# Attention sinks stored between the key tiles: two score matmuls of 208 columns in place of four

## What was changed

The key buffer gets 16 places for sinks behind each tile of 128 keys. ScalarE copies the sinks there once for each group of heads. The two 64-key blocks and the third that a query block needs then lie in one run of 208 columns with the 16 sinks among them, so that one matmul takes all; the order of the rows of the split value tiles follows. The mask has the same gap, three patterns in one order, is cast to bf16, and is loaded on the GpSimd queue instead of the SyncE queue. Key DMAs write three pieces of 128 keys instead of one of 384.

```diff
-    d_msk = din("masks", [128, 608])
+    d_msk = din("masks", [128, 3 * SW])
...
-    k_c = [sb(f"k_c{i}", [128, 2, EXT], BF16, at) for i in range(2)]
+    k_c = [sb(f"k_c{i}", [128, 2, NT, 128 + NS], BF16, at) for i in range(2)]
...
-    msk = sb("msk", [128, 608], F32, at)
+    msk = sb("msk", [128, 3 * SW], BF16, at)
...
-            s.dma_start(out=msk[:], in_=d_msk).then_inc(s_tab, 16)
             s.dma_start(out=bo_pc[:], in_=d_bo).then_inc(s_tab, 16)
-            s.wait_ge(s_snk, 32)
+            s.wait_ge(s_snk, 48)
...
-                s.dma_start(out=v_lo[g % 2][0:64], in_=v_t[g % 2][0:64]).then_inc(s_vs[g % 2], 16)
-                s.dma_start(out=v_lo[g % 2][64:80], in_=snk).then_inc(s_vs[g % 2], 16)
-                s.dma_start(out=v_up[g % 2][16:80], in_=v_t[g % 2][64:128]).then_inc(s_vs[g % 2], 16)
-                s.dma_start(out=v_up[g % 2][0:16], in_=snk).then_inc(s_vs[g % 2], 16)
+                s.dma_start(out=v_lo[g % 2][16:80], in_=v_t[g % 2][0:64]).then_inc(s_vs[g % 2], 16)
+                s.dma_start(out=v_lo[g % 2][0:16], in_=snk).then_inc(s_vs[g % 2], 16)
+                s.dma_start(out=v_up[g % 2][0:64], in_=v_t[g % 2][64:128]).then_inc(s_vs[g % 2], 16)
+                s.dma_start(out=v_up[g % 2][64:80], in_=snk).then_inc(s_vs[g % 2], 16)
...
-                                dst = k_c[g % 2][row:row + 32, h // 2, off:off + ln]
+                                dst = k_c[g % 2][row:row + 32, h // 2, 3 * i - 6:3 * i - 3, 0:128]
+                                src = src.rearrange("p (b q) -> p b q", q=128)
...
             g.dma_start(out=snk_t[:], in_=d_snk_t).then_inc(s_snk, 16)
+            g.dma_start(out=msk[:], in_=d_msk).then_inc(s_snk, 16)
...
             def scores(j):
                 g, pp, qt = j // 16, j // 8 % 2, j % 8
-                c = j // 8
                 if j % 16 == 0:
+                    t.wait_ge(s_sk, 2 * (g + 1))
...
-                key = [k_c[g % 2][:, pp, (2 * qt + b) * 64:(2 * qt + b) * 64 + 192] for b in range(2)]
-                snk = snk_t[:, c * NS:(c + 1) * NS]
+                rows = k_c[g % 2][:, pp, :, :].rearrange("p t k -> p (t k)")
+                key = [rows[:, qt * 144 + 64 * b:qt * 144 + 64 * b + SW] for b in range(2)]
                 ps = ps_s[j % 2]
-                t.matmul(ps[:, 0:192], q[0], key[0], start=True, stop=True)
-                t.matmul(ps[:, 192:208], q[0], snk, start=True, stop=True)
-                t.matmul(ps[:, 208:224], q[1], snk, start=True, stop=True)
-                t.matmul(ps[:, 224:416], q[1], key[1], start=True, stop=True).then_inc(s_sc, 1)
+                t.matmul(ps[:, 0:SW], q[0], key[0], start=True, stop=True)
+                t.matmul(ps[:, SW:2 * SW], q[1], key[1], start=True, stop=True).then_inc(s_sc, 1)
...
-                m0 = 0 if qt == 0 else 208
-                m1 = 400 if qt == 7 else 192
+                m0 = 0 if qt == 0 else SW
+                m1 = 2 * SW if qt == 7 else SW
...
+            def place_sinks(g):
+                if g == 0:
+                    sc.wait_ge(s_snk, 48)
+                if g >= 2:
+                    sc.wait_ge(s_sc, 16 * (g - 1))
+                for pp in range(2):
+                    c = 2 * g + pp
+                    snk = snk_t[:, c * NS:(c + 1) * NS].rearrange("p (o s) -> p o s", o=1)
+                    sc.activation(k_c[g % 2][:, pp, :, 128:128 + NS], snk.broadcast_to([128, NT, NS]),
+                                  AF.Copy).then_inc(s_sk, 1)
...
                         first_features(kind, x, i)
+                        if kind == "k" and i == 0:
+                            place_sinks(x)
```

More of the change, by code:

```diff
@@ L306, in build_program @@
         s_snk = sem("s_snk")
+        s_sk = sem("s_sk")
         s_z = sem("s_z")
@@ L552, in _ @@
                         if j == 0:
-                            t.wait_ge(s_snk, 32)
+                            t.wait_ge(s_snk, 48)
                             t.wait_ge(s_z, 1)
@@ L680, in maxima @@
                 qt = j % 8
-                m0 = 0 if qt == 0 else 208
-                m1 = 400 if qt == 7 else 192
+                if j == 0:
+                    v.wait_ge(s_snk, 48)
+                m0 = 0 if qt == 0 else SW
+                m1 = 2 * SW if qt == 7 else SW
                 v.tensor_tensor_reduce(sm[j % 2][:, 0:SW], ps_s[j % 2][:, 0:SW], msk[:, m0:m0 + SW],
@@ L715, in _ @@
                         if not tables:
-                            v.wait_ge(s_tab, 80)
+                            v.wait_ge(s_tab, 64)
                             tables = True
@@ L826, in _ @@
                         if not tables:
-                            sc.wait_ge(s_tab, 80)
+                            sc.wait_ge(s_tab, 64)
                             tables = True
                         first_features(kind, x, i)
+                        if kind == "k" and i == 0:
+                            place_sinks(x)
                     elif kind == "g":
@@ L928, in _prep_inputs @@
             last[:, 128:192] = NEG
-        gap = np.zeros((64, NS), f)
-        masks = np.tile(np.concatenate([first, gap, mid, gap, last], axis=1), (2, 1))
+        gap = np.zeros((64, 64 + NS), f)
+        masks = np.tile(np.concatenate([np.concatenate([m[:, :64], gap, m[:, 128:]], axis=1)
+                                        for m in (first, mid, last)], axis=1), (2, 1))
         in_maps.append(dict(
```

## What the kernel has to compute

```python
s_band = jnp.einsum('bhnqd,bhnkd->bhnqk', Qb, Kband) * scale      # 3 * 64 keys per query block
s_band = jnp.where(mask, s_band, -jnp.inf)
s_sink = jnp.einsum('bhnqd,hsd->bhnqs', Qb, sinks) * scale        # 16 sinks per head
p = jax.nn.softmax(jnp.concatenate([s_sink, s_band], axis=-1), axis=-1)
O = jnp.einsum('bhnqs,hsd->bhnqd', p[..., :S], sinks) + jnp.einsum('bhnqk,bhnkd->bhnqd', p[..., S:], Vband)
y = O.reshape(B, nh, L, d).transpose(0, 2, 1, 3).reshape(B, L, nh * d)
...
s = y @ Wo.T + bo
g = _silu(_L0_ffn_ref(xn, L0_ffn_w_gate_up, L0_ffn_w_down))
x = x + s * g
```

## The kernel as it stood

| | |
|---|---|
| time, median of 3 runs (lowest to highest) | 1942.97 us (1939.36 to 1944.91) |
| the profiled execution's own time | 1943.71 us |
| its span on the slowest core (all cores) | 1942.2 us (1932.5 to 1942.2) |
| busy share of the span: TensorE matmuls, weight loads, VectorE, ScalarE, GpSimd | 98%, 51%, 27%, 20%, 7% |
| chain of work that ended last: TensorE, DMA | 96%, 2% |
| attention steps: from, to | 151.7 us, about 802 us |
| 16-column sink matmuls (two lines) | 2 x 128, mean 173 and 169 ns |
| 192-column key matmuls (two lines) | 2 x 128, mean 246 and 243 ns |
| mask and maximum on VectorE, 128x208 | 2 x 128, mean 373 ns on the first line |
| granted TensorE clock, mean over the span | 0.995 to 0.998 of full speed on the 8 cores |

### Profiler output for the unedited kernel

One profiled execution on the slowest core, in us unless ns is written; L12 is line 12 of the kernel. 1 busy time (PEld: TensorE's weight loads), 2 busy tenths in 40 slices (PEclk: granted clock), 3 DMA queues, 4 the chain that ended last, 5 costly groups with the idle time before them and its releaser, 6 DMA issues.

```text
span 1942.2 us, 28954 instructions; the slowest of 8 cores (1932.5 to 1942.2 us)
## 1 busy us (share of the span) xinstructions
PE 1905.2 (98%) x10768; PEld 988.5 (51%) x10768; DVE 521.1 (27%) x1530; ACT 387.9 (20%) x999; POOL 137.1 (7%) x263
## 2 busy tenths in 40 slices
PE   4999999999999999999999999999999999999999
PEld 3655556667565665444444444444444444444444
DVE  5445454645555554300001010101010010100101
ACT  2313344434434344400000000000000000000000
POOL 1000000000000000000000000000000000000000
PEclk8999999999999999999999999999999999999999
DMA  8753546463553745354444444444755565555651
GB/s 207 179 99 62 101 68 113 83 121 71 96 102 67 129 83 94 70 98 76 76 76 76 76 76 76 76 76 76 161 110 110 97 121 98 107 112 95 124 99 37
DMA packets 101991, 188.24 MB, mean 97 GB/s; under 512 B 44624, under 2 KB 54224, under 8 KB 100704
## 3 DMA queue, kind: packets, MB, share of 16 engines
q0 software_dynamic: 37184, 134.40, 42.0%
q1 hardware_dynamic: 62368, 47.81, 8.7%
q10 hardware_dynamic: 2304, 4.20, 0.6%
HBM read 294.53 MB, written 12.65 MB: 158 GB/s over the span
## 4 chain that ended last, share of the span: by engine, by line
PE 96%; DMA 2%; ACT 0%; DVE 0%; issue 0%; DVEq 0%; POOL 0%; ACTq 0%; SPq 0%; POOLq 0%
PE bank L471 58%; PE bank L574 23%; PE bank L584 6%; PE bank L464 6%; DMA w<-w_slots 1%; PE ps_t L500 1%; DMA u_tok<-u_ext 1%; PE ps_s L491 1%; PE ps_s L488 1%; PE ps_o L515 0%; PE ps_o L516 0%; PE ps_o L518 0%; PE ps_o L517 0%; PE ps_tr L533 0%; ACT xn_tok L748 0%
## 5 line engine op out<-in xcount | busy, mean ns | idle before, releaser
L471 PE MATMUL bank<-xn,w 128*128 128x512 bf16 (+1 forms) x5376 | 1138.2, 372 | 0.0
L471 PEld LDWEIGHTS bank<-xn,w 128*128 128x128 bf16 x5376 | 521.8, 98 | 572.7 <-issue 2.4
L574 PE MATMUL bank<-h_hi,w 128*128 128x512 bf16 x1312 | 288.4, 379 | 0.0
L436 POOL DMA_DIRECT2D w<-w_slots x252 | 133.1, 530 | 1759.2 <-PE bank L471 1103.0
L574 PEld LDWEIGHTS bank<-h_hi,w 128*128 128x128 bf16 x1312 | 128.4, 98 | 154.8
L670 DVE TENSOR_TENSOR h_hi<-tg,bank 128x512 bf16<-128x512 f32 x82 | 56.4, 688 | 511.5 <-PE bank L471 511.5
L574 PE MATMUL bank<-h_lo,w 128*128 128x512 bf16 x736 | 164.1, 379 | 0.0
L731 DVE SCALAR_TENSOR_TENSOR ob<-bank,bo_sb,tg 128x512 f32<-128x512 f32 x32 | 24.0, 751 | 504.0 <-PE bank L584 504.0
L777 ACT ACTIVATE tg<-bank 128x512 f32<-128x512 f32 x82 | 49.0, 597 | 506.4 <-PE bank L471 506.3
L848 ACT ACTIVATE tg<-bank 128x512 f32<-128x512 f32 x32 | 19.1, 597 | 533.4 <-PE bank L574 533.4
L464 PE MATMUL bank<-w,xn 128*128 128x256 bf16 x1008 | 118.3, 276 | 4.0 <-DMA w<-w_slots 4.0
(11 more groups left out here) (63 smaller groups left out, 970.1 us busy)
## 6 DMA issues: line engine op xcount, KB each, us to landing
w<-w_slots POOLq DMA_DIRECT2D x254, 512.0 KB, 5.6
u_tok<-u_ext SPq DMA_DIRECT2D x9, 1024.0 KB, 12.3
ut<-u_t SPq DMA_DIRECT2D x32, 256.0 KB, 5.4
out_t<-ob SPq DMA_DIRECT2D x32, 256.0 KB, 2.8
k_c<-xr SPq DMA_DIRECT2D x192, 24.0 KB, 2.1
q_pad<-xr SPq DMA_DIRECT2D x128, 32.0 KB, 2.8
o_scr<-o_buf ACTq DMA_DIRECT2D x16, 256.0 KB, 6.0
o_sb<-o_scr SPq DMA_DIRECT2D x4, 1024.0 KB, 15.1
```

The source lines that it names most:

```text
L436: g.dma_start(out=buffers[b][:], in_=d_w[i]).then_inc(s_w[b], 16)
L471: ins = t.matmul(p[:, 0:ln], w[:, kc * 128:(kc + 1) * 128], xn[:, kc, lo:lo + ln], start=(kc == 0), stop=(kc == 15))
L574: ins = t.matmul(pg[hf][:], w[:, ic * 128:(ic + 1) * 128], hid(s * 16 + ic)[:, hf * 512:(hf + 1) * 512], start=(s == 0 and ic == 0), stop= ...
```

## Forecast, written ahead of the run

The prediction took TensorE to bound the kernel in the 128 steps the change acts on. From 1943.0 us it took 4.6 us saved and added 0.5 us for the mask, giving 1938.9 us, range 1933 to 1944.

## Timing with the edit

The edit hardly moved the run time (-0.29%).

| | before | after |
|---|---|---|
| time, median of 9 runs | 1942.97 us | 1937.14 us |
| ratio of the times, with its 95% interval | | 0.9971 [0.9962, 0.9980] |
| span on the slowest core (all cores) of the profiled execution | 1942.2 us (1932.5 to 1942.2) | 1935.4 us (1926.3 to 1935.4) |
| first to last score matmul (core 0 before, core 1 after) | 648.0 us | 643.2 us |
| TensorE matmuls, all | 10,768 | 10,512 |

The kernel became faster by 0.29%, with an interval from 0.20% to 0.38%; the predicted time was 1938.9 us.

The account below looks back on a forecast made before the run.

Parts of the forecast that it names:

- the overhead of two short matmuls: In each of 128 steps, the cost beyond streamed columns that goes: four matmuls take 0.22 us before, 0.184 us after.
- TensorE bounds the stretch without a gap: In the 128 steps, only TensorE's own time per step counts; VectorE and ScalarE wait for it.
- A saving of 0.036 us a step: In the score matmuls of each step, 0.22 us falls to 0.184 us; 128 times, 4.6 us saved.
- A charge of 0.5 us for the mask: While the first tiles load, the mask with its cast joins the weights' queue: 0.5 us added.
- a bf16 mask would change VectorE's time: In the masking of the steps, bf16 changes only VectorE's time, off the path; no size given.
- keys landing in three pieces of 256 bytes instead of one of 768: In the key transfers, 12,288 more packets, but no score matmul shows a wait for keys: nothing charged.
- 43 ns for each of 12,288 more packets: On the key queue, the mean packet price gives 33 us of all 16 engines, spread over 700 us half idle.
- The rival that made the kernel slower: Key packets delay weights 1.5 us in seven stages, 10.5 us against 4.6 gained: 1949 us; slower by over 0.3% had 0.09.
- 16 small copies can go to ScalarE: ScalarE places the sinks in 16 small copies, being 20% busy; no time added in the sum.
- The chances: For the whole kernel: faster by over 0.3% 0.30, within 0.3% 0.61, slower by over 0.3% 0.09.

## Afterwards

### Why the prediction was right

The main cause: each attention step issued two matmuls of only 16 columns, and such a short matmul took about 25 ns of TensorE, where its columns are worth 7 ns. Merging them into their neighbours of 192 columns keeps the same 416 columns and drops two such floors per step (the least time from the start of one matmul to the start of the next). The stretch of the 128 steps went from 648.0 to 643.2 us. With the four matmuls put back and everything else of the change kept, it was 647.8 us, and the time stood at 0.9991 [0.9981, 1.0002] of the kernel before. With each 208 columns cut into two of 104 instead, as many matmuls and weight loads as before the change, it was 643.9 us, and the time 0.9973 [0.9962, 0.9985]. With 200 + 8 and 8 + 200 columns, the short ones half as long, it was 648.7 us: they cost no less for it, 25 ns each. So it is the shortness of the matmuls that was dear, not their number. The prediction spoke only of the overhead of two short matmuls; its sum came from measured starts and would have been the same if the number of matmuls had been the cause.

The Trainium skill, page "TensorE: Matmul & The Clock Gate", section "Wait — 56ns, not 53.3ns?", says that start-to-start of matmuls never drops below about 25 ns however few columns they have, and that a long one pays about 2.5 ns beside its columns. The runs here agree, with 25 to 26 ns at 8 and 16 columns and 2.8 ns for each matmul added at 104 columns.

The prediction, point by point:

- That TensorE bounds the stretch without a gap, so that what it saves per step is saved in the end: right but for three short waits. Within the stretch TensorE waited for ScalarE three times, 2.1 us together before and 2.3 us after. What follows the last step kept its length (1140.6 and 1140.5 us on the slowest cores), and these waits took back no more than 0.2 us of the saving.
- A saving of 0.036 us a step, 4.6 us in all, by the starts within one step: right, 38 ns and 4.8 us over 127 step intervals. The starts in a timeline are given to 10 ns, a quarter of the gain sought; the first and last start of a line, given to 0.1 us over 127 intervals, tell it to about 1 ns. A step read off by 10 ns would have changed the sum by 1.3 us, so that it came within 0.2 us is in part luck.
- A charge of 0.5 us for the mask in the queue of the weights: not to be told from nothing. With the mask alone moved and cast, the kernel took 0.9996 [0.9987, 1.0006] of the time before. That a bf16 mask would change VectorE's time did not come true: masking took 375 ns with either. The predicted time of 1938.9 us lay 1.8 us above the median of 1937.14 us; 0.7 us of that are this charge and the 0.2 us by which the steps' saving was too low, and the rest is smaller than the interval of the ratio (0.9962 to 0.9980, 3.5 us wide).
- That keys landing in three pieces of 256 bytes instead of one of 768 cost nothing on the path: right. The work that they make for the DMA engines was put far too high: 43 ns for each of 12,288 more packets, the mean of their queue, gave 528 us of one engine. The queue's share, as a mean of the eight cores, is 8.74% and 8.79% in the two kernels with one piece (the kernel before, and it with the mask moved) and 8.99% to 9.09% in the four with three. That is 0.20 to 0.35 points of 16 engines over some 1935 us, 62 to 108 us of one engine or 5 to 9 ns a packet, so the mean price of a packet is no price for cutting the same bytes finer. The rival that made the kernel slower, in which these packets hold up weight transfers by 1.5 us in each of seven stages, did not come about: after the change TensorE waited for no weight within the steps, on any core.
- That 16 small copies can go to ScalarE, which is 20% busy, at no charge: right. They take 312 ns each, and no score matmul waited for them.
- The chances put 0.61 on a change within 0.3% and 0.30 on a larger gain. The measured 0.29% has an interval of 0.20% to 0.38%, so the bound lies inside it. The saving in the steps alone is 4.8 / 1943 = 0.25%; whether the rest of the change adds something could not be resolved.

What sets the 25 ns is open. Every matmul here came with its own weight load, which the records give 95 to 98 ns and which overlaps the matmuls before it. Four loads within 0.18 us cost nothing extra beside matmuls of 104 columns, but a matmul without a load of its own was not tried.

### What to carry to other kernels

On an engine that runs without a gap, look for instructions whose distance from start to start is far over what their columns are worth, and give their columns to a neighbour: here that was worth 38 ns a step for two matmuls. Only short ones pay; four matmuls of 104 columns cost only 0.7 us / 127 = 5.5 ns a step more than two of 208. Where between 16 and 104 columns the gain ends was not tried. When cores start a stretch at times that scatter by more than the gain, measure the stretch from the first to the last record of one line, on cores with the same granted clock.

### What the runs showed of the hardware that was not expected

On some cores of each kernel the stretch of the steps is longer by 1.7 us: before it is 648.0 us on four cores and 649.7 us on the other four; after it is 643.2 to 643.3 us on six and 644.9 us on two. The two lengths stand 1.5 to 1.8 us apart in all six kernels measured (these two, the three that cut the score matmuls otherwise, and the one with the mask alone moved), the longer on two to four cores of eight; lengths of the same kind are compared above. In the kernel before, between cores 0 and 1, the difference sits in one place, just ahead of the last two steps. Windows of core 0 (us, busy us with counts by engine, granted TensorE clock, DMA share, GB/s):

```profile
780.00:790.00 10.00, 8.18 (x64) 4.69 (x64) 4.39 (x23) 6.45 (x21) 0.53 (x1) 1.00 0.45 79
790.00:800.00 10.00, 9.95 (x61) 5.13 (x61) 4.28 (x16) 4.13 (x13) 0.53 (x1) 1.00 0.31 55
```

and of core 1:

```profile
780.00:790.00 10.00, 9.98 (x76) 5.63 (x74) 4.18 (x19) 3.97 (x11) 0.89 (x2) 1.00 0.35 54
790.00:800.00 10.00, 8.35 (x45) 4.01 (x46) 4.29 (x21) 6.08 (x21) 0.17 (x1) 0.83 0.39 79
```

In these slices TensorE stands still for 1.7 to 1.8 us on either core, mostly while it waits for ScalarE. On core 0 the granted clock stays at full speed (2.4 GHz); on core 1 it falls in the same slice, to a mean of 0.83 over 10 us, which is 1.7 us lost, and from 794 to 796 us its mean is 0.50, the lower of the two levels (1.2 GHz). The timeline of core 1 shows the wait and the 16 projection matmuls behind it, which take 5.30 us where the next 16 take 3.61 us:

```profile
791.37 0.38 PE L500 MATMUL ps_t<-id_bf,p 128*128 128x128 bf16 x4 [1.39 <-ACT pt L796]
...
792.36 5.30 PE L471 MATMUL bank<-xn,w 128*128 128x512 bf16 x16
...
798.16 3.61 PE L471 MATMUL bank<-xn,w 128*128 128x512 bf16 x16
```

The same short idle time thus went with a fall of the clock on one core and not on the other; what tells them apart was not tried.
